# Two-layer graph attention with experts: half of the attention's transposes by a DMA crossbar transfer, and masked maxima of 1024 columns

## The chip, the cores and the metric

The kernel runs on the 8 cores of one Trainium2 chip. Each core computes 256 of the 2048 output rows, and every core computes the whole first layer for itself, so the cores don't exchange anything. The metric is the device time of the slowest core in microseconds (us). A core has TensorE (PE: matmuls and transposes, and PEld, its weight loads), VectorE (DVE), ScalarE (ACT), GpSimd (POOL), SyncE (SP, which here issues nearly all DMA transfers) and 16 DMA engines. TensorE writes to PSUM, 8 banks of 512 fp32 columns; VectorE and ScalarE read it; everything else is in SBUF.

## What is computed

Four steps on x (2048 x 128), each on the layer-normed x with the result added to x. The change touches the first only:

```python
q, k, v = x @ Wq.T + bq, x @ Wk.T + bk, x @ Wv.T + bv     # x: layer-normed, 2048 x 128
scores = q @ k.T / sqrt(128)
scores = where(adj > 0, scores, -9e15)                     # adj: 2048 x 2048 int32
x = x + elu(softmax(scores, axis=-1) @ v)
```

After it come a mixture of 8 experts (two of them weigh in for each token), a second attention over the same graph (each core for its own 256 rows), and a second mixture of experts.

## The kernel before

Rows are taken in 16 tiles of 128 (n = 0 to 15; in the code n = 4 g + u), keys in 16 blocks of 128, and two tiles make a pair. For each tile:

- SP loads the tile's row of `adj` (1 MB) into a ring of three (`adj_load`, L462). VectorE turns keys 0 to 1023 into an additive mask, GpSimd keys 1024 to 2047, in four pieces (`mask_columns`, L472). `adj_load` of tile n waits for both masks of tile n - 3.
- TensorE makes the scores in four chunks of 512 keys, each three float16 matmuls of split halves into PSUM bank 0 to 3 (`chunk_pe`, L497).
- VectorE adds the mask, writes `z` (fp32, a ring of two tiles) and takes the maximum, an instruction for each chunk (`masked_max0`, L518), then joins the four maxima (L522).
- ScalarE takes the exponential of 2048 columns in one instruction, with the row sum (`exp_act`, L530).
- TensorE transposes the exponentials in four quarters of four 128 x 128 blocks, fp32, into PSUM bank 4 or 5 (`turn_pe`, L541).
- `spill` drains each quarter twice: ScalarE writes the float16 rounding (the high half, L559), VectorE the float16 remainder (the low half, L554), both into `pT16`, a ring of two pairs.
- The values of the pair before are multiplied in float16 with the 256 rows of the pair, three matmuls a key block (`values_pe`, L581). They are spread behind the quarters' transposes: each quarter of an even or odd tile is followed by two of the 16 key blocks. `values_pe` waits for all drains of its pair at its first part.
- Once a pair is complete: `out_act` (L589), `turn_back_pe` (L596), `elu_act` (L610, L611), `elu_dve` (L617, L620).

The order on each engine is written out by hand: `attention_pe` (L996), `attention_dve` (L1042), `attention_act` (L1094). On TensorE the scores of tile n + 1 come ahead of the transposes of tile n. On VectorE the order in a tile is: the maxima of tile n + 1, the low halves of quarters 0 and 1, `elu_dve` (odd tiles), the inverse of the row sum, the mask of tile n + 2, the low halves of quarters 2 and 3. On ScalarE: `out_act` (even tiles), the four high halves, the exponential of tile n + 1, `elu_act` (even tiles). Some tiles carry other work too: `t_pe`, `t_act` and `t_dve` in tiles 2, 5 and 9, the weights' splits (L971, L977), and from tile 8 the first statistics, norm and gates of the expert stage.

In SP's queue (L1634 on) the adjacency loads stand in order, with the weights between them: `w1a` behind load 4, eight issues of `b1a` and some more (`b1b` to `gbias2`) behind load 6, eight of `w2a` behind load 8, and `w1b` and `w2b` behind load 15. The tail of the stage is the last pair: its values in four parts of four key blocks, with expert matmuls (`hidden_pe`) between them.

Of the kernel before, what the change touches and what calls it, by code (L numbers as in the profile page):

```python
# [17 lines left out]
CHUNKS = N // GW  # L18
EXPERTS = 8
# [15 lines left out]
def two_layer_graph_moe(nc, a, out):  # L35
# [4 lines left out]
    with ctx:  # L40
# [44 lines left out]
        w2b = sb("w2b", [P, EXPERTS * 2 * D])  # L85
        b1a = sb("b1a", [P, EXPERTS])
# [38 lines left out]
        bank = [ctx.enter_context(nc.psum_tensor(f"bank{i}", [P, GW], f32)) for i in range(8)]  # L125
# [315 lines left out]
        class Attention:  # L441

            def __init__(self, name):
                self.s = {k: sem(f"{name}_{k}") for k in (
                    "mask_made", "mask_made_gp", "spilled_hi", *(f"adj_loaded{r}" for r in range(ADJ_RING)), "scores_ready",
# [5 lines left out]
        QUARTERS = TILES // 4  # L451
# [24 lines left out]
        def mask_waits(A, g, u):  # L476
            n = GROUP * g + u
            return ((adj_loaded(A, n), 16 * (n // ADJ_RING) + 16),
                    (A.s["masked"], CHUNKS * (n - 1) if n >= OWN + 2 else 0))

# [21 lines left out]
        def scores_pe(pe, A, g, u):  # L502
            n = GROUP * g + u
            held(pe, (t_lo, g + 1))
            for c in range(CHUNKS):
                held(pe, (A.s["masked"], CHUNKS * (n - 1) + c + 1))
                chunk_pe(pe, A, n, c)
# [3 lines left out]
        def masked_max0(dve, A, g, u):  # L511
            n, w = GROUP * g + u, u % 2
            held(dve, (A.s["mask_made"], n + 1), (A.s["turned"], QUARTERS * (n - 1)),
                 (A.s["exp_done"], n - 1), (A.s["max_negated"], n - 1))
            for c in range(CHUNKS):
                held(dve, (A.s["scores_ready"], CHUNKS * n + c + 1),
                     (A.s["mask_made_gp"], n + 1 if c >= CHUNKS // 2 else 0))
                dve.tensor_tensor_reduce(z[:, w, c * GW:(c + 1) * GW], bank[c][:, :],  # L518
                                         mask_of(n)[:, c * GW:(c + 1) * GW], 1.0, -3.0e38,
                                         ALU.add, ALU.max, mx4[:, w, c:c + 1]).then_inc(A.s["masked"], 1)  # L520
            held(dve, (A.s["masked"], CHUNKS * (n + 1)))
            dve.tensor_reduce(neg_max[:, w:w + 1], mx4[:, w, :], AX.X, ALU.max, negate=True)\  # L522
# [13 lines left out]
        def turn_pe(pe, A, g, u, q):  # L536
            n = GROUP * g + u
            held(pe, (A.s["exp_done"], n + 1),
                 (A.s[f"spilled{q % 2}"], 2 * n + q // 2))
# [7 lines left out]
        def spill(eng, who, A, g, u, quarters=range(QUARTERS)):  # L547
            n, pair = GROUP * g + u, 2 * g + u // 2
            for q in quarters:
                src = bank[4 + q % 2][:, :].rearrange("p (j i) -> p j i", i=P)  # L550
                keys, rows = slice(4 * q, 4 * q + 4), slice((u % 2) * P, (u % 2 + 1) * P)
                if who == "dve":
                    held(eng, (A.s["spilled_hi"], QUARTERS * n + q + 1))
# [3 lines left out]
                held(eng, (A.s["turned"], QUARTERS * n + q + 1),  # L557
# [1377 lines left out]
```

## Time and profile before

| | |
|---|---|
| time, median of 3 runs | 253.18 us (253.08 to 254.01) |
| span of the profiled execution, slowest core | 250.1 us (8 cores: 247.5 to 250.1) |
| exponentials of the 16 tiles start | 21.15 to 130.4 us |
| TensorE, VectorE, ScalarE, GpSimd busy | 91%, 79%, 62%, 49% of the span |
| HBM read | 21.35 MB |

The span runs from the first to the last instruction of the core. The profiled execution's whole device time isn't listed beside its span; the median time is 3.1 us longer than that span. "Idle before" in a row is the time for which the engine stood still ahead of that instruction, and the arrow names what it waited for.

### The profile page before, as it was taken

What the parts mean: (1) busy time and instruction counts of PE and PEld (TensorE: products, weight loads), DVE (VectorE), ACT (ScalarE), POOL (GpSimd) and SP (SyncE); (2) the same over time, 40 slices, a digit from 0 to 9 for tenths busy, and PEclk for the clock granted to TensorE, in tenths of its full rate; (3) what the DMA queues carried; (4) which work ended last, traced back from release to release, by engine and by line L of the source; (5) the groups of instructions that cost most, each with busy time, mean ns of one, the idle gap of its engine ahead of it and who ended that gap; (6) DMA issues with size and microseconds to landing.
All of it is one profiled execution on the core that took longest, in us unless ns stands there. A gap on an engine that the chain in (4) does not pass through costs nothing.

```text
span 250.1 us, 4808 instructions; the slowest of 8 cores (247.5 to 250.1 us)
## 1 busy us (share of the span) xinstructions
PE 228.8 (91%) x1545; PEld 161.1 (64%) x1545; DVE 196.4 (79%) x619; ACT 155.5 (62%) x274; POOL 123.2 (49%) x173
## 2 busy tenths in 40 slices
PE   2899879999999998999998889899999969799896
PEld 1556547886777776777786755454555533598695
DVE  2979999888989899998977637989499766764544
ACT  3645777557676776777657775644747635872451
POOL 3879998666567799767001250263754260300100
PEclk9999999999999999999999999999999998999999
DMA  6886875598542525880000000000000000000000
GB/s 171 254 276 198 257 204 132 176 237 180 169 157 88 169 94 168 272 234 1 3 0 0 3 1 0 0 3 0 3 3 1 0 0 0 4 0 3 0 0 21
DMA packets 8845, 21.77 MB, mean 87 GB/s; under 512 B 2635, under 2 KB 6390, under 8 KB 6518
## 3 DMA queue, kind: packets, MB, share of 16 engines
q1 hardware_dynamic: 8528, 21.22, 29.2%
q10 hardware_dynamic: 294, 0.26, 0.4%
q8 instruction: 12, 0.20, 0.3%
q14 instruction: 11, 0.09, 0.1%
HBM read 21.35 MB, written 0.13 MB: 86 GB/s over the span
## 4 chain that ended last, share of the span: by engine, by line
PE 42%; issue 20%; DVE 18%; POOL 10%; ACT 6%; DMA 2%; SPq 0%; DVEq 0%; POOLq 0%; ACTq 0%
PE bank L497 8%; PE bank L581 7%; PE bank L541 6%; DVE z L518 4%; POOL mask_slot L472 4%; PE bank L1525 3%; PE bank L1613 3%; PE bank L855 2%; DVE pT L554 2%; PE bank L1588 2%; DMA x<-in_x 2%; DVE hid_ring L845 2%; POOL gm_e L729 2%; POOL x L800 2%; PE bank L825 2%
## 5 line engine op out<-in xcount | busy, mean ns | idle before, releaser
L472 POOL TENSOR_SCALAR mask_slot<-slotA 128x256 bf16<-128x256 int32 x56 | 65.8, 1175 | 21.1 <-DVE mx L518 17.9
L559 ACT ACTIVATE pT<-bank 128x512 f16<-128x512 f32 x64 | 38.0, 597 | 29.8 <-PE bank L541 29.5
L581 PE MATMUL bank<-pT,v 128*128 128x256 f16 x384 | 51.4, 273 | 0.0
L554 DVE TENSOR_TENSOR pT<-bank,pT 128x512 f16<-128x512 f32 x64 | 42.9, 685 | 9.4 <-ACT pT L559 8.4
L497 PE MATMUL bank<-xT,tT 128*128 128x512 f16 x192 | 44.4, 381 | 0.0
L541 PE MATMUL bank<-ident,z 128*128 128x128 f32 x256 | 38.4, 274 | 4.0 <-DVE pT L554 3.2
L581 PEld LDWEIGHTS bank<-pT,v 128*128 128x128 f16 x384 | 37.4, 98 | 3.8
L541 PEld LDWEIGHTS bank<-ident,z 128*128 128x128 f32 x256 | 29.6, 141 | 9.9 <-issue 5.1
L518 DVE CUSTOM_DVE_ANT_0 z<-bank,mask_slot 128x512 f32<-128x512 f32 x56 | 35.2, 684 | 0.6
L855 PE MATMUL bank<-hid_ring,w2a 128*128 128x512 f32 x64 | 33.7, 611 | 0.8 <-DVE hid_ring L845 0.8
L530 ACT ACTIVATE z<-z,neg_max 128x2048 f32<-128x2048 f32 x16 | 31.9, 1993 | 0.0
L497 PEld LDWEIGHTS bank<-xT,tT 128*128 128x128 f16 x192 | 18.9, 99 | 19.7 <-issue 0.8
L832 ACT ACTIVATE hid_ring<-bank,b1a 128x512 f32<-128x512 f32 x32 | 21.9, 688 | 15.2 <-PE bank L825 15.0
L845 DVE TENSOR_TENSOR hid_ring<-hid_ring,bank 128x512 f32<-128x512 f32 x32 | 21.0, 678 | 7.4 <-PE bank L838 7.4
L825 PE MATMUL bank<-xT,w1a 128*128 128x512 f16 x72 | 20.2, 391 | 0.0
L729 POOL TENSOR_TENSOR gm_e<-euler,gm_max 128x4 f32<-128x4 f32 (+1 forms) x5 | 4.8, 955 | 29.6 <-DVE gm_max L687 29.6
L855 PEld LDWEIGHTS bank<-hid_ring,w2a 128*128 128x128 f32 x64 | 12.2, 194 | 5.3 <-DVE hid_ring L845 1.7
L825 PEld LDWEIGHTS bank<-xT,w1a 128*128 128x128 f16 x72 | 9.5, 147 | 5.4 <-issue 3.7
L800 POOL TENSOR_TENSOR x<-x,pre_xn 128x128 f32<-128x128 f32 x16 | 8.8, 580 | 6.7 <-DVE gate_terms L747 6.5
L244 ACT ACTIVATE xT<-bank 128x512 f16<-128x512 f32 (+1 forms) x8 | 4.6, 570 | 8.9 <-PE bank L234 8.9
L472 POOL TENSOR_SCALAR mask_own<-slotA 128x256 bf16<-128x256 int32 x8 | 9.1, 1142 | 1.6 <-DMA slotA<-in_adj 1.2
L472 DVE TENSOR_SCALAR mask_slot<-slotA 128x1024 bf16<-128x1024 int32 x14 | 9.7, 695 | 0.0
(226 smaller groups left out, 355.2 us busy)
## 6 DMA issues: line engine op xcount, KB each, us to landing
slotA<-in_adj SPq DMA_DIRECT2D x16, 1024.0 KB, 6.3
x<-in_x SPq DMA_DIRECT2D x4, 256.0 KB, 5.4
w1b_raw<-in_w1b SPq DMA_DIRECT2D x1, 1024.0 KB, 8.9
w2b<-in_w2b SPq DMA_DIRECT2D x1, 1024.0 KB, 11.9
raw<-in_w1a SPq DMA_DIRECT2D x1, 512.0 KB, 7.3
w2a<-in_w2a SPq DMA_DIRECT2D x8, 64.0 KB, 5.5
raw<-in_wqkv ACTq DMA_DIRECT2D x1, 192.0 KB, 3.3
b1a<-in_b1a SPq DMA_DIRECT2D x8, 0.5 KB
```

The costliest lines, as they stand in the source:

```text
L472: return eng.tensor_scalar(mask_of(n)[:, cols], adj_slot[:, n % ADJ_RING, cols], 0.0, MASKED, ALU.is_le, ALU.mult)
L497: mm = pe.matmul(bank[c][:, :], tT[:, s, bass.ts(n, P)], xT[:, c, t, :], start=k == 0, stop=k == 2)
L518: dve.tensor_tensor_reduce(z[:, w, c * GW:(c + 1) * GW], bank[c][:, :], mask_of(n)[:, c * GW:(c + 1) * GW], 1.0, -3.0e38, ALU.add, ALU.max ...
L530: act.activation(z[:, u % 2, :], z[:, u % 2, :], ACT.Exp, bias=neg_max[:, w:w + 1], accum_out=rowsum[:, u:u + 1]).then_inc(A.s["exp_done"], 1)
L541: mm = pe.transpose(bank[4 + q % 2][:, j * P:(j + 1) * P], z[:, u % 2, :][:, (4 * q + j) * P:(4 * q + j + 1) * P], ident[:, :])
L554: eng.tensor_tensor(pT16[:, u // 2, keys, 1, rows], src, pT16[:, u // 2, keys, 0, rows], ALU.subtract).then_inc(A.s[f"spilled{q % 2}"], 1)
L559: eng.activation(pT16[:, u // 2, keys, 0, rows], src, ACT.Copy).then_inc(A.s["spilled_hi"], 1)
L581: mm = pe.matmul(bank[6 + w][:, 0:PAIR * P], v16[:, j, s, :], pT16[:, w, j, t, :], start=j == 0 and n == 0, stop=j == TILES - 1 and n == 2)
L825: mm = pe.matmul(bank[b][:, :], w1a_units[:, s, :, e], turned_x(pre, i, g)[:, t, :], start=n == 0, stop=n == 2)
L832: act.activation(hid[e % H_RING], bank[e % HIDDEN_BANKS][:, :], ACT.Gelu, bias=b1a[:, e:e + 1], scale=1.0 / WSCALE).then_inc(fired, 1)
L845: dve.tensor_tensor(hid[e % H_RING], hid[e % H_RING], bank[SPREAD_BANKS[g % 2]][:, :], ALU.mult)\
L855: pe.matmul(out_bank[:, :], w2a[:, e, :], hid[e % H_RING], start=False, stop=e == EXPERTS - 1)\
```

## The change

Keys 0 to 1023 (quarters 0 and 1) go the old way: transposed by TensorE, drained by `spill`. Keys 1024 to 2047 go another way:

- `stage_hi_act`: ScalarE copies the 1024 exponentials of the tile from `z` to float16, in SBUF, directly behind the exponential. `stage_lo_dve`: VectorE writes the float16 remainder beside it. The staging buffer `side` is the second half of `hid_ring` and holds two tiles (512 KB each), high and low half of a block side by side.
- `cross_sp`: SP issues one DMA crossbar transpose of the tile's 16 blocks of 128 x 128 float16 elements, from `side` to `pT16`. The crossing of tile n stands ahead of adjacency load n + 5 in SP's queue; the last five stand behind load 15, ahead of `w1b`.
- `values_pe` waits for the drains of keys 0 to 1023 at its first part and for the two crossings at its third quarter (key block 8).
- `stage_hi_act` of tile n waits for crossing n - 2, which reads the same half of `side`.

The number of drains falls to two a tile for each engine. The values' 16 key blocks are now spread over four parts of a pair (four blocks behind each remaining transpose). Banks 0 to 3 become one PSUM tensor, and the masked maxima are two instructions of 1024 columns, each of which waits for two chunks and releases both.

```diff
+        side = hid_ring[:, H_RING // 2:H_RING, :].bitcast(f16).rearrange("p (w h) (t i) -> p w (h t) i", w=2, i=P)\
+            .rearrange("p w (t s) i -> p w t s i", s=2)
...
-        bank = [ctx.enter_context(nc.psum_tensor(f"bank{i}", [P, GW], f32)) for i in range(8)]
+        score_banks = ctx.enter_context(nc.psum_tensor("score_banks", [P, N], f32))
+        bank = [score_banks[:, i * GW:(i + 1) * GW] for i in range(CHUNKS)]
+        bank += [ctx.enter_context(nc.psum_tensor(f"bank{i}", [P, GW], f32)) for i in range(CHUNKS, 8)]
...
         def masked_max0(dve, A, g, u):
             n, w = GROUP * g + u, u % 2
-            held(dve, (A.s["mask_made"], n + 1), (A.s["turned"], QUARTERS * (n - 1)),
-                 (A.s["exp_done"], n - 1), (A.s["max_negated"], n - 1))
-            for c in range(CHUNKS):
-                held(dve, (A.s["scores_ready"], CHUNKS * n + c + 1),
-                     (A.s["mask_made_gp"], n + 1 if c >= CHUNKS // 2 else 0))
-                dve.tensor_tensor_reduce(z[:, w, c * GW:(c + 1) * GW], bank[c][:, :],
-                                         mask_of(n)[:, c * GW:(c + 1) * GW], 1.0, -3.0e38,
-                                         ALU.add, ALU.max, mx4[:, w, c:c + 1]).then_inc(A.s["masked"], 1)
...
+            held(dve, (A.s["mask_made"], n + 1), (A.s["turned"], TURNS * (n - 1)),
+                 (A.s["staged_lo"], n - 1), (A.s["exp_done"], n - 1), (A.s["max_negated"], n - 1))
+            for h in range(SWEEPS):
+                cols = slice(h * SWEEP_W, (h + 1) * SWEEP_W)
+                held(dve, (A.s["scores_ready"], CHUNKS * n + (h + 1) * CHUNKS // SWEEPS),
+                     (A.s["mask_made_gp"], n + 1 if h >= SWEEPS // 2 else 0))
+                dve.tensor_tensor_reduce(z[:, w, cols], score_banks[:, cols], mask_of(n)[:, cols], 1.0, -3.0e38,
+                                         ALU.add, ALU.max, mx4[:, w, h:h + 1]).then_inc(A.s["masked"], 1)
...
+        def stage_hi_act(act, A, n):
+            held(act, (A.s["exp_done"], n + 1), (A.s[f"crossed{n % 2}"], 16 * (n // 2)))
+            act.activation(staged(n)[:, :, 0, :], z[:, n % 2, SIDE_COLS].rearrange("p (t i) -> p t i", i=P), ACT.Copy)\
+               .then_inc(A.s["staged_hi"], 1)
+
+
+        def stage_lo_dve(dve, A, n):
+            held(dve, (A.s["staged_hi"], n + 1))
+            dve.tensor_tensor(staged(n)[:, :, 1, :], z[:, n % 2, SIDE_COLS].rearrange("p (t i) -> p t i", i=P),
+                              staged(n)[:, :, 0, :], ALU.subtract).then_inc(A.s["staged_lo"], 1)
+
+
+        def cross_sp(sp, A, n):
+            rows = slice((n % 2) * P, (n % 2 + 1) * P)
+            held(sp, (A.s["staged_lo"], n + 1), (A.s["out_ready"], n // 2 - 1))
+            sp.dma_start_transpose(pT16[:, (n // 2) % 2, SIDE:TILES, :, rows].rearrange("p t s i -> p (t s) i"),
+                                   staged(n).rearrange("p t s i -> p (t s i)")).then_inc(A.s[f"crossed{n % 2}"], 16)
...
         def values_pe(pe, A, pair, w, part, parts):
             if part == 0:
-                held(pe, (A.s["spilled0"], 2 * PAIR * (pair + 1)), (A.s["spilled1"], 2 * PAIR * (pair + 1)))
-
-
+                held(pe, (A.s["spilled0"], PAIR * (pair + 1)), (A.s["spilled1"], PAIR * (pair + 1)))
             step = TILES // parts
+            if part * step == SIDE:
+                held(pe, (A.s["crossed0"], 16 * (pair + 1)), (A.s["crossed1"], 16 * (pair + 1)))
...
                     if g == 0 and u == 0:
                         v_dve(dve, 1)
-                    spill(dve, "dve", A, g, u, (0, 1))
+                    spill(dve, "dve", A, g, u, (0,))
+                    stage_lo_dve(dve, A, GROUP * g + u)
...
-                    spill(dve, "dve", A, g, u, (2, 3))
+                    spill(dve, "dve", A, g, u, (1,))
...
                     if not (last and u == GROUP - 1):
                         exp_act(act, A, g + (u + 1) // GROUP, (u + 1) % GROUP)
+                        stage_hi_act(act, A, GROUP * g + u + 1)
                     if there and u % 2 == 0:
                         elu_act(act, A, pair, w)
...
+            LOADED_AHEAD = 5
             for n in range(TILES):
                 if n < 2:
                     sp.wait_ge(x_loaded[2 * n + 1], 16)
+                if n >= LOADED_AHEAD:
+                    cross_sp(sp, A, n - LOADED_AHEAD)
                 adj_load(sp, A, n)
...
+            for n in range(TILES - LOADED_AHEAD, TILES):
+                cross_sp(sp, A, n)
             sp.dma_start(w1b_raw[:, :], a["w1b"]).then_inc(w1b_loaded, 16)
```

In the code of the new kernel `QUARTERS` (4) is `TURNS` (2); `SIDE` is 8, the first key block that crosses.

## Rows read from the trace of the kernel before

**Rows 1.** The page, part 1: busy time, share of the span, instructions.

```profile
PE 228.8 (91%) x1545; PEld 161.1 (64%) x1545; DVE 196.4 (79%) x619; ACT 155.5 (62%) x274; POOL 123.2 (49%) x173
```

**Rows 2.** Windows cut at the exponentials' starts; columns in the first line.

```profile
core 0: us, PE busy (x) PEld busy (x) DVE busy (x) ACT busy (x) POOL busy (x), PEclk, DMA share, GB/s
21.00:42.00 21.00, 18.62 (x141) 12.73 (x139) 20.36 (x50) 14.90 (x23) 19.65 (x21) 1.00 0.77 215
...
56.20:63.80 7.60, 7.60 (x58) 5.63 (x56) 6.70 (x17) 5.89 (x12) 5.08 (x6) 1.00 0.67 151
63.80:71.00 7.20, 7.20 (x57) 5.54 (x55) 6.61 (x17) 4.67 (x8) 4.07 (x4) 1.00 0.45 146
...
92.80:101.00 8.20, 7.34 (x56) 5.44 (x55) 7.64 (x20) 5.45 (x10) 7.71 (x8) 1.00 0.49 136
...
123.20:130.40 7.20, 7.20 (x57) 5.55 (x55) 5.82 (x15) 4.67 (x9) 0.00 (x0) 1.00 0.00 0
```

**Rows 3.** Timeline of TensorE in tile 5: start, us, engine, line, out<-in, count.

```profile
56.19 2.75 PE L497 MATMUL bank<-xT,tT 128*128 128x512 f16 x12
58.78 0.60 PE L541 MATMUL bank<-ident,z 128*128 128x128 f32 x4
59.22 0.82 PE L581 MATMUL bank<-pT,v 128*128 128x256 f16 x6
59.87 0.60 PE L541 MATMUL bank<-ident,z 128*128 128x128 f32 x4
```

**Rows 4.** Timeline of VectorE in tiles 5, 9 and 11.

```profile
61.14 0.69 DVE L554 TENSOR_TENSOR pT<-bank,pT 128x512 f16<-128x512 f32 x1 [0.40 <-ACT pT L559]
61.75 0.41 DVE L617 SCALAR_TENSOR_TENSOR x<-post_xn,x 128x256 f32<-128x256 f32 x1
...
90.88 0.71 DVE L617 SCALAR_TENSOR_TENSOR x<-post_xn,x 128x256 f32<-128x256 f32 x1
...
101.73 1.21 DVE L977 SCALAR_TENSOR_TENSOR w1a<-raw,w1a 128x1024 f16<-128x1024 f32 x1
102.86 0.68 DVE L518 CUSTOM_DVE_ANT_0 z<-bank,mask_slot 128x512 f32<-128x512 f32 x1
```

**Rows 5.** Timeline of ScalarE: a 1024-column copy and a drain.

```profile
94.75 1.04 ACT L971 ACTIVATE w1a<-raw 128x1024 f16<-128x1024 f32 x1
...
95.96 0.59 ACT L559 ACTIVATE pT<-bank 128x512 f16<-128x512 f32 x1
```

**Rows 6.** Waits, 42 to 130 us: in total, times, the longest.

```profile
PE bank L541 <- DVE pT L554: 0.9, 1, 0.9
```

**Rows 7.** Page, parts 6 (KB each, us to landing) and 3 (packets, MB, share).

```profile
slotA<-in_adj SPq DMA_DIRECT2D x16, 1024.0 KB, 6.3
...
w2b<-in_w2b SPq DMA_DIRECT2D x1, 1024.0 KB, 11.9
raw<-in_w1a SPq DMA_DIRECT2D x1, 512.0 KB, 7.3
...
out<-x SPq DMA_DIRECT2D x1, 64.0 KB, 1.6
...
q1 hardware_dynamic: 8528, 21.22, 29.2%
```

**Rows 8.** SP's issues: the adjacency loads (ns), then `b1a` and `w2a` (start, us).

```profile
L465 SPq DMA_DIRECT2D slotA<-in_adj x16: 327/328/474, 6.5 to 99.9; - x16
...
36.53 5.18 SPq L1654 DMA_DIRECT2D b1a<-in_b1a  x8
...
48.89 5.07 SPq L1664 DMA_DIRECT2D w2a<-in_w2a  x8
```

**Rows 9.** Timeline of the tail: the last exponential's end, a drain, the last values.

```profile
132.29 0.19 ACT L530 ACTIVATION_READ_ACCUMULATOR z<-z,neg_max 128x1 f32 x1
...
133.39 0.62 ACT L559 ACTIVATE pT<-bank 128x512 f16<-128x512 f32 x1
...
142.34 2.78 PE L581 MATMUL bank<-pT,v 128*128 128x256 f16 x24
```

More of the change, by code:

```diff
@@ L18 @@
 CHUNKS = N // GW
+SWEEPS = 2
+SWEEP_W = N // SWEEPS
 EXPERTS = 8
@@ L444, in __init__ @@
                 self.s = {k: sem(f"{name}_{k}") for k in (
-                    "mask_made", "mask_made_gp", "spilled_hi", *(f"adj_loaded{r}" for r in range(ADJ_RING)), "scores_ready",
+                    "mask_made", "mask_made_gp", "spilled_hi", "staged_hi", "staged_lo", "crossed0", "crossed1", *(f"adj_loaded{r}" for r in range(ADJ_RING)), "scores_ready",
                     "masked", "max_negated", "exp_done", "turned", "spilled0", "spilled1", "inverted", "out_ready",
@@ L450, in two_layer_graph_moe @@
         STEPS = TILES // 2
-        QUARTERS = TILES // 4
+        TURNS = 2
+        SIDE = TILES // 2
+        SIDE_COLS = slice(SIDE * P, N)
         def mask_of(n):
@@ L543, in turn_pe, with staged, spill @@
             mm.then_inc(A.s["turned"], 1)
-        def spill(eng, who, A, g, u, quarters=range(QUARTERS)):
+        def staged(n):
+            return side[:, n % 2, :, :, :]
+        def stage_hi_act(act, A, n):
[11 more added lines that the diff above has]
+                                   staged(n).rearrange("p t s i -> p (t s i)")).then_inc(A.s[f"crossed{n % 2}"], 16)
+        def spill(eng, who, A, g, u, quarters=range(TURNS)):
             n, pair = GROUP * g + u, 2 * g + u // 2
@@ L556, in spill @@
                     continue
-                held(eng, (A.s["turned"], QUARTERS * n + q + 1),
+                held(eng, (A.s["turned"], TURNS * n + q + 1),
                      (A.s["out_ready"], pair - 1))
@@ L1015, in attention_pe @@
                         hidden_pe(pe, 0, 0, 1)
-                    for q in range(QUARTERS):
+                    for q in range(TURNS):
                         if q == 1 and old_there and u % 2 == 0:
@@ L1020, in attention_pe @@
                         if there:
-                            values_pe(pe, A, pair, w, QUARTERS * (u % 2) + q, PAIR * QUARTERS)
+                            values_pe(pe, A, pair, w, TURNS * (u % 2) + q, PAIR * TURNS)
                         if q == 1 and GROUP * g + u == EARLY_TURN:
@@ L1096, in attention_act @@
             exp_act(act, A, 0, 0)
+            stage_hi_act(act, A, 0)
             v_act(act, 1)
@@ L1105, in attention_act @@
                         v_act(act, 2 + u)
-                    for q in range(QUARTERS):
+                    for q in range(TURNS):
                         spill(act, "act", A, g, u, (q,))
```

17 lines of the change are left out of this document (8 added, 9 removed).

## The prediction

> **What bounds the kernel now.** I read the page first: TensorE is busy for 91% of the span, VectorE for 79%, ScalarE for 62% [rows 1]. A share of the span doesn't say what an edit inside one stage is worth, so the second view is the table of windows, cut at the starts of the exponentials, one row for each row tile of the attention, all at a granted clock of 1.00 [rows 2]. There are three kinds of tile. In 8 of the 12 between 42.1 and 130.4 us TensorE is busy without a gap (7.2 us of 7.2; 7.6 where it has a `t_pe` too) and VectorE has about 1 us to spare. In 4, between 85.1 and 116 us, where other work is put on VectorE, VectorE gives the pace (7.64 us of 8.20 in the longest). The first three (21 to 42 us) are VectorE's too (20.36 of 21.00). The waits say the same: between 42 and 130 us TensorE's transposes waited 0.9 us in all for a drained bank [rows 6]. So the stage has two nearly equal bounds, and a change must ease both. DMA moves 146 GB/s at 0.45 of its time in such a tile and is no bound now [rows 2].
>
> **Transposes leave TensorE.** The timeline of one tile gives its parts [rows 3]: twelve score matmuls take 58.78 - 56.19 = 2.59 us, one quarter (four transposes, then six value matmuls) 59.87 - 58.78 = 1.09, of which the transposes are 59.22 - 58.78 = 0.44. Four quarters and half of a pair's turning back (0.22) make 2.59 + 4.36 + 0.22 = 7.17, the 7.2 of the windows. Two quarters' transposes go: -0.88, which leaves 6.29. The values keep all their matmuls.
>
> **VectorE.** After a 512-column remainder the next instruction starts 0.61 us on (61.14 to 61.75), and the maxima are as long (0.68 us of busy time). A 1024-column remainder with two SBUF inputs, the form that `stage_lo_dve` uses, took 102.86 - 101.73 = 1.13 [rows 4]. So one wide instruction saves some 0.09 against two narrow ones: 0.18 for the maxima (between 0 and that: no row shows one that reads two banks) and 0.09 for the remainder, -0.27 a tile. Against this: an instruction with both inputs in SBUF is slowed beside a busy GpSimd. The same `elu_dve` form took 0.41 in one tile and 0.71 in another [rows 4], so the remainder may cost 1.13 to 1.96. I take 1.2, nearer to the row of its own shape, so the net is -0.2. Waiting for two chunks instead of one delays the first maximum by up to one chunk (0.65), and costs nothing where VectorE is late anyway.
>
> **ScalarE.** Two 0.59 us drains make way for one 1024-column copy, whose like took 1.04 [rows 5]: -0.14. But the copy stands directly behind the exponential and ahead of `elu_act` and the first drain. Queued behind it are that drain and then VectorE's `spill`, and with them `stage_lo_dve`. ScalarE is busy for 4.7 to 5.9 us of a tile [rows 2] and stays below the new floor, so I charge 0.1 a tile for the later order.
>
> **The compute sum.** In the 8 TensorE tiles the new floors are 6.29 for TensorE and 5.6 to 6.5 for VectorE (its busy time less 0.2), so close that two queues in program order can't hold both; I give back 0.2: 8 x (0.88 - 0.2) = 5.4. The 4 VectorE tiles and the first three gain 0.2 each: 1.4. The later order costs 8 x 0.1 = 0.8. That is 6.0 us gained if every crossing is on time.
>
> **What a crossing costs.** The trace has no crossbar transfer. Its 512 KB is bounded by the nearest rows [rows 7]. To landing: 1.6 us (a 64 KB store) to 11.9 (`w2b`, 1 MB, two loads ahead of it); the same bytes took 7.3 (`w1a`), the masks' 1 MB 6.3. I take 6.3, as nothing is read from HBM, plus 0.45 of issue. Engine time: a tile's adjacency load keeps 16 engines for 0.45 x 7.2 = 3.2 us [rows 2], so half the bytes are 1.6 us if bytes decide. If pieces decide it is far more: 16 blocks by 128 partitions are 2048 pieces of 256 B, and the kernel's 8528 packets took 29.2% of 16 engines x 250.1 us, 137 ns each, which makes 2048 x 137 / 16 = 17.5 us. I take the byte end, as those packets were mostly HBM reads of larger size, and keep the other for the range. SP's queue: an adjacency load takes 0.33 us of it and one of `b1a`'s small ones 0.65 [rows 8]; how long a crossing holds the queue is not in the trace.
>
> The Trainium skill (Advanced Engine Details and Errata, X-Bar Transpose (TRN2)) says that transposing DMAs run about as fast as plain ones, at 350 to 400 GB/s. By it the engine time would be an estimated 1.4 us, near the byte end; no run here shows it yet.
>
> **What waits for a crossing.** First, `stage_hi_act` of tile n+2 overwrites what crossing n reads. `stage_lo_dve` ends some 6.5 us after a tile's score matmuls start, and the copy two tiles on begins at 2 x 6.4 + 1.8, so a crossing has about 8 us from issue to landing; 6.75 fits with little over. Second, the values' third quarter reads it some 3 us later. Third, `adj_load(n)` now stands behind crossing n-5 in SP's queue. Its ring slot is free at about the time when that crossing can be issued, and mask tiles have several us of slack. But crossing 2 stands behind 9 us of small issues (`b1b` to `gbias2`, `b1a`'s 5.18 among them) and crossing 4 behind 5.07 us of `w2a` [rows 8]; I charge 1.0 us for both.
>
> **The tail.** Tile 15 has no next tile as cover. The last exponential ends at 132.5, the last pair's second half of values starts at 142.34, 9.8 us later [rows 9]. In the new order: copy 1.04, `elu_act` 0.9 (132.48 to 133.39), drain 0.6, remainder 0.65, `stage_lo_dve` 1.13: staged 4.3 us behind the exponential; plus 0.45 + 6.3 it has landed at 11.1, so TensorE waits 1.3 us (0 at 1.6 us of landing, 6.9 at 11.9). Nothing is saved there.
>
> **Sum.** -6.0 + 1.0 + 1.3 = -3.7 us. The profiled execution had a span of 250.1 us; the median of the runs, 253.18, is 3.1 more, and what lies around the span doesn't change. I forecast a span of 246.4 and a time of 249.5.
>
> **Rivals.** (a) *The crossing's rate becomes the bound*, the case that ends slower. If each one holds SP's queue for longer than 6.1 us (a tile less the adjacency issue), or the 16 engines for over 3.2 us while adjacency loads run (6.4 after), the stage runs at that pace. With a hold of 8 us: the first is staged at about 27 us, the last has landed at 27 + 16 x 8 + 2 = 157, against 142.3 when its values are wanted: +14.7, 268 us. By the packet end, 27 + 280 + 2 = 309, it would be some 420. For it: short pieces are dear in the rows. Against it: the DMA engines are idle for half of such a tile [rows 2]. The Trainium skill (VectorE: DVE Perf Modes, The three transpose paths) lists 1309 ns for a 128x128 16-bit block by the crossbar against 390 on TensorE; if the 16 blocks ran one after another at that price, an estimated 21 us a tile, this rival would hold at its far end.
> (b) *The rate is fine, the latency isn't.* With a ring of two, two tiles take the crossing's latency plus the 4.8 us between its landing and the next issue. At 9.5 us a tile is (9.5 + 4.8) / 2 = 7.15, the pace of before. What the VectorE tiles gain (1.4) stays, the tail waits 4.3 + 9.5 - 9.8 = 4.0: 255.8. At 8.5 a tile is 6.65, the gain 8 x 0.5 + 1.4 - 0.8, the tail 3.0 and the queue 1.0: 252.6, no change. For it: landing times of 7.3 and 11.9 stand in the trace [rows 7]. Against: those loads read HBM.
> (c) *The transposes weren't the bound after all*, as VectorE's dearer SBUF remainder (1.96) makes every tile VectorE's: 8 tiles gain nothing. This also ends within a microsecond or two of no change.
>
> **Chances.** Forecast 0.45; (b) at 8.2 to 9.2 us, or (c): 0.12, no change; (b) above: 0.15, near 256; (a): 0.28, from 258 up without a good upper end. About 0.5% (1.3 us) is what a measurement can tell from no change; so faster 0.45, same 0.12, slower 0.43. The likeliest case alone spans 246.5 to 251.5. The range goes from 246, where the crossing costs nothing in the tail and VectorE gives no gap, to 275, which takes in (b) and the half of (a) with holds below some 8.5 us.
>
> **What would show it.** Right: the starts of the exponentials come every 6.3 to 6.6 us between 42 and 85 us, TensorE stays gapless, crossings land within 8 us of issue, and the only new wait of size is a value matmul on a crossing in the tail. Wrong by (a): the issues of the crossings follow one another without a pause on SP's queue, or the DMA share is above 0.9, and ScalarE's copy waits for a DMA in each tile. By (b): the same wait with an idle SP queue. By (c): `stage_lo_dve` well above 1.3 us and VectorE gapless. The forecast rests most on the price of 6.75 us, which no row of this kernel shows.

## The result, and the profile after

The changed kernel takes 254.94 us (median of 12 runs) against 253.09 us for the kernel before: a ratio of 1.0068, with a 95% interval of 1.0038 to 1.0099. Forecast were 249.5 us and a gain. The measured loss is 0.7%, just past the 0.5% that the prediction took for no change. Some executions of every kernel here are slower by some per cent; the medians include them, the ratios and their intervals leave them out.

The profiled execution has a span of 252.2 us on its slowest core, 2.1 more than before (core 0 in both). Part 1 of its page answers to [rows 1]:

```profile
PE 217.3 (86%) x1417; PEld 147.2 (58%) x1417; DVE 191.1 (76%) x539; ACT 152.2 (60%) x258; POOL 125.4 (50%) x173
...
PEclk9999999989999999999999799999999997999999
DMA  6794899189998999894444850000000000000000
...
q1 hardware_dynamic: 41808, 29.61, 47.3%
```

The compute went as meant: TensorE is busy for 11.5 us less and VectorE for 5.3 us less. Neither shows in this core's span, so the difference is idle time. In the last lines the DMA engines, half idle before, are at 0.8 to 0.9 through nearly all slices of the attention, and queue 1 has 33,280 packets more. Windows of both kernels in the same 20 us stretches show where TensorE went idle. First the kernel before (columns: the stretch, its length, then busy us of PE, PEld, DVE, ACT, POOL with counts, granted clock, DMA share, GB/s):

```profile
40.00:60.00 20.00, 20.00 (x151) 15.10 (x150) 17.54 (x45) 14.29 (x23) 12.60 (x12) 1.00 0.70 168
60.00:80.00 20.00, 20.00 (x150) 15.06 (x149) 18.05 (x44) 14.28 (x25) 14.24 (x12) 1.00 0.41 131
```

Then the changed kernel:

```profile
40.00:60.00 20.00, 15.79 (x99) 10.70 (x98) 13.82 (x25) 11.20 (x14) 10.33 (x10) 0.91 0.70 160
60.00:80.00 20.00, 15.78 (x109) 10.67 (x108) 15.19 (x28) 10.68 (x17) 10.37 (x11) 1.00 1.03 198
80.00:100.00 20.00, 18.47 (x130) 12.62 (x127) 16.71 (x37) 14.61 (x27) 17.17 (x17) 1.00 1.08 277
```

TensorE, gapless before, stands still for 4.2 us in each of the first two stretches, and no compute engine is near its limit. The DMA share is 0.70 in the first of them and over 1.0 in the next two (a share over 1 can only mean that the times of packets overlap). Who waited is in the waits from 42 to 130 us (total, times, longest); before, the same view of core 0 had no wait on DMA, and 0.9 us on TensorE [rows 6]:

```profile
POOL mask_slot L481 <- DMA slotA<-in_adj: 19.2, 5, 8.0
ACT hid_ring L561 <- DMA pT<-hid_ring: 16.0, 6, 4.2
DVE pT L585 <- ACT pT L590: 10.8, 5, 3.7
ACT pT L590 <- PE bank L549: 10.2, 10, 2.4
```

Two waits on DMA, and behind them the compute engines waiting for each other. GpSimd waits for adjacency loads, which on this core it never had to between 42 and 130 us before (on three others once, for 2.3 to 3.4 us). ScalarE's copy (L561) waits for the crossing that still reads its half of `side`. What the transfers themselves waited for is in the timeline of SP's queue: start, and the us for which the issue holds the queue:

```profile
39.69 0.43 SPq L1689 DMA_DIRECT2D b1b<-in_b1b  x1
...
40.98 5.95 SPq L1691 DMA_DIRECT2D b1a<-in_b1a  x8
...
49.40 2.63 SPq L574 DMA_TRANSPOSE pT<-hid_ring  x1
52.13 0.51 SPq L474 DMA_DIRECT2D slotA<-in_adj  x1
52.69 6.40 SPq L574 DMA_TRANSPOSE pT<-hid_ring  x1
59.19 0.53 SPq L474 DMA_DIRECT2D slotA<-in_adj  x1
59.76 5.10 SPq L1701 DMA_DIRECT2D w2a<-in_w2a  x8
64.96 3.29 SPq L574 DMA_TRANSPOSE pT<-hid_ring  x1
68.35 0.52 SPq L474 DMA_DIRECT2D slotA<-in_adj  x1
68.97 8.31 SPq L574 DMA_TRANSPOSE pT<-hid_ring  x1
77.37 0.53 SPq L474 DMA_DIRECT2D slotA<-in_adj  x1
78.00 5.07 SPq L574 DMA_TRANSPOSE pT<-hid_ring  x1
...
106.27 1.64 SPq L574 DMA_TRANSPOSE pT<-hid_ring  x1
```

From 39.7 to 83 us the queue is never free. The small issues hold it for 9.7 us, `w2a` for 5.1, and each crossing for 2.6 to 8.3 us, not the 0.45 that I had taken. The one at 106.27, with no load left ahead of it, is short: 1.64 us. ScalarE and GpSimd in the same stretch (start, us, and in brackets the idle time before and its releaser):

```profile
70.70 1.06 ACT L561 ACTIVATE hid_ring<-z 128x1024 f16<-128x1024 f32 x1 [2.65 <-DMA pT<-hid_ring]
```

```profile
59.26 4.46 POOL L481 TENSOR_SCALAR mask_slot<-slotA 128x256 bf16<-128x256 int32 x4 [8.01 <-DMA slotA<-in_adj]
...
77.54 3.33 POOL L481 TENSOR_SCALAR mask_slot<-slotA 128x256 bf16<-128x256 int32 x3 [6.67 <-DMA slotA<-in_adj]
```

The mask at 59.26 needs load 7. That load was issued at 52.13; before, at 44.32. The small issues stood ahead of it before too (35.20 to 44.23 us). New are that load 6, behind crossings 0 and 1, went 4.3 us later (39.12 against 34.83), that the small issues took 0.6 longer, and that crossing 2 stands between with a hold of 2.6 us. The copy at 70.70 waits for crossing 4, which had been staged since 57.4 and was issued at 64.96, behind crossing 3's hold and `w2a`.

How the time splits: the last exponential starts at 131.39 us (before 130.40), and from there to the end are 120.8 us (before 119.7). The stage lost 1.0, the tail 1.1.

Core 0 is one of eight that run the same program, and the time is that of the slowest. The cores' spans are 243.4 to 252.2 us, before 247.5 to 250.1; their mean is 247.98, before 248.74. All eight show both waits, 13.9 to 19.2 us for the masks and 10.7 to 16.5 for the copy, but five of them (1, 2, 3, 4 and 7) start the last exponential 1.4 to 3.8 us earlier than before. So on the mean of the cores the change is a gain of 0.8 us where 3.7 were forecast, and what makes it a loss is that the cores lie further apart. No run shows why the same program spreads more.

### The profile page after: what moved, and what is told of

Same layout as the page of the kernel before. It is cut to its first block, busy times and chain, and to the rows that moved or that the text cites. A ratio compares the mean times of both kernels' runs of the same rounds, so it can differ in the third digit from the quotient of the medians.

```text
span 252.2 us, 4447 instructions; the slowest of 8 cores (243.4 to 252.2 us)
## 1 busy us (share of the span) xinstructions
PE 217.3 (86%) x1417; PEld 147.2 (58%) x1417; DVE 191.1 (76%) x539; ACT 152.2 (60%) x258; POOL 125.4 (50%) x173
## 3 DMA queue, kind: packets, MB, share of 16 engines
q1 hardware_dynamic: 41808, 29.61, 47.3%
## 4 chain that ended last, share of the span: by engine, by line
PE 20%; issue 19%; DMA 14%; DVE 12%; POOL 8%; SPq 8%; ACT 6%; DVEq 0%; ACTq 0%; POOLq 0%
DMA pT<-hid_ring 14%; SPq L574 3%; SPq L1691 2%; PE score_banks L1559 2%; PE bank L612 2%; PE score_banks L1622 2%; DVE hid_ring L876 2%; POOL mask_slot L481 2%; PE bank L1647 2%; POOL gm_e L760 2%; POOL x L831 2%; PE score_banks L886 1%; PE score_banks L856 1%; DVE pT L585 1%; ACT z L1398 1%
## 5 line engine op out<-in xcount | busy, mean ns | idle before, releaser
L481 POOL TENSOR_SCALAR mask_slot<-slotA 128x256 bf16<-128x256 int32 x56 | 66.7, 1192 | 24.4 <-DMA slotA<-in_adj 19.2
L506 PE MATMUL score_banks<-xT,tT 128*128 128x512 f16 x192 | 44.1, 379 | 2.8 <-DVE tT L417 1.6
L528 DVE CUSTOM_DVE_ANT_0 z<-score_banks,mask_slot 128x1024 f32<-128x1024 f32 x28 | 33.1, 1217 | 3.1 <-PE score_banks L506 3.0
L863 ACT ACTIVATE hid_ring<-score_banks,b1a 128x512 f32<-128x512 f32 x32 | 21.9, 688 | 17.1 <-PE score_banks L856 16.8
L506 PEld LDWEIGHTS score_banks<-xT,tT 128*128 128x128 f16 x192 | 18.4, 98 | 23.5 <-DVE tT L417 2.6
L585 DVE TENSOR_TENSOR pT<-bank,pT 128x512 f16<-128x512 f32 x32 | 21.8, 681 | 12.0 <-ACT pT L590 12.0
L590 ACT ACTIVATE pT<-bank 128x512 f16<-128x512 f32 x32 | 18.6, 601 | 13.7 <-PE bank L549 13.7
L561 ACT ACTIVATE hid_ring<-z 128x1024 f16<-128x1024 f32 x16 | 16.9, 1057 | 16.3 <-DMA pT<-hid_ring 16.0
L549 PE MATMUL bank<-ident,z 128*128 128x128 f32 x128 | 19.9, 280 | 2.0 <-ACT z L539 0.9
L856 PE MATMUL score_banks<-xT,w1a 128*128 128x512 f16 x72 | 19.6, 381 | 0.0
L567 DVE TENSOR_TENSOR hid_ring<-z,hid_ring 128x1024 f16<-128x1024 f32 x16 | 19.4, 1215 | 0.0
L886 PE MATMUL score_banks<-hid_ring,w2a 128*128 128x512 f32 x32 | 17.4, 633 | 0.0
```

The costliest lines, as they stand in the source:

```text
L481: return eng.tensor_scalar(mask_of(n)[:, cols], adj_slot[:, n % ADJ_RING, cols], 0.0, MASKED, ALU.is_le, ALU.mult)
L506: mm = pe.matmul(bank[c][:, :], tT[:, s, bass.ts(n, P)], xT[:, c, t, :], start=k == 0, stop=k == 2)
L528: dve.tensor_tensor_reduce(z[:, w, cols], score_banks[:, cols], mask_of(n)[:, cols], 1.0, -3.0e38, ALU.add, ALU.max, mx4[:, w, h:h + 1]).t ...
L549: mm = pe.transpose(bank[4 + q % 2][:, j * P:(j + 1) * P], z[:, u % 2, :][:, (4 * q + j) * P:(4 * q + j + 1) * P], ident[:, :])
L567: dve.tensor_tensor(staged(n)[:, :, 1, :], z[:, n % 2, SIDE_COLS].rearrange("p (t i) -> p t i", i=P), staged(n)[:, :, 0, :], ALU.subtract) ...
L585: eng.tensor_tensor(pT16[:, u // 2, keys, 1, rows], src, pT16[:, u // 2, keys, 0, rows], ALU.subtract).then_inc(A.s[f"spilled{q % 2}"], 1)
```

## The experiments

Times are medians; each ratio is against the kernel before, measured beside it (252.4 to 253.2 us). The theory going in: the compute saving of some 6 us or more is there, and the place of the other transfers in SP's queue ate it.

**Both groups of issues moved out of the way.**

```diff
-                if n == 6:
+                if n == 2:
                     for dst, name in ((b1b[:, :], "b1b"), (b2b[:, :], "b2b"), (acol[:, :], "acol")):
...
-                if n == 8:
-                    for k in range(EXPERTS):
...
             for n in range(TILES - LOADED_AHEAD, TILES):
                 cross_sp(sp, A, n)
+                if n == 11:
+                    for k in range(EXPERTS):
+                        sp.dma_start(w2a[UNITS * k:UNITS * (k + 1), :, :],
```

> The changed kernel, with the small issues (b1b to gbias2) moved from behind adjacency load 6 to behind load 2, and the eight of w2a from behind load 8 to behind crossing 11. Nothing else changes. Theory Q (SP's queue): in the changed kernel crossing 2 stands behind 9.7 us of small issues (39.7 to 49.35 us) and crossing 4 behind 5.1 us of w2a, and loads 7 to 10 behind the crossings, so the copy of tiles 4 to 9 waits for crossings (16.0 us on core 0) and GpSimd's masks for loads (19.2 us). With the order mended both waits fall below 5 us each, the tiles 4 to 8 go back from 8 us to 6.6 us, and the time is 4 to 6 us below the changed kernel's 254.9: 249.5. Theory R (rate of the 16 DMA engines, share above 1.0 between 60 and 100 us): loads and crossings want more than the engines give whatever the order, the waits only shift; 253.5 to 255. Theory L (a staging ring of two is too short for a landing of 5 to 10 us): 253 to 254, the copy's wait stays above 10 us.

Measured: 243.81 us, 0.9633 [0.9599, 0.9668]: 11.1 us below the changed kernel. Its waits, and L574 on SP's queue (holds in ns, min/median/max):

```profile
POOL mask_slot L481 <- DMA slotA<-in_adj: 4.2, 4, 1.7
ACT hid_ring L561 <- DMA pT<-hid_ring: 3.1, 3, 2.1
```

```profile
L574 SPq DMA_TRANSPOSE pT<-hid_ring x16: 1939/3492/5812, 27.8 to 126.1; - x16
```

And its windows:

```profile
40.00:60.00 20.00, 18.35 (x134) 13.38 (x134) 18.22 (x33) 14.38 (x21) 15.36 (x14) 1.00 1.10 260
60.00:80.00 20.00, 19.92 (x143) 14.17 (x142) 19.41 (x38) 15.38 (x23) 15.84 (x13) 1.00 1.09 243
80.00:100.00 20.00, 19.58 (x140) 13.81 (x139) 19.77 (x43) 15.81 (x28) 18.89 (x22) 1.00 1.00 235
```

The waits on DMA are down from 35.2 us to 7.3, TensorE and VectorE are both near 20 of 20 from 60 us on, and the crossings still hold the queue for 3.5 us at the median. So a dear crossing by itself doesn't cost the gain. The order is worth 11.1 us, where the prediction had charged 1.0 and the expectation had 4 to 6. On the mean of the cores it is 9.9 us (238.05 against 247.98).

**The same moves in the kernel before.** The edit is the one above, with `w2a` directly ahead of `w1b`.

> The control of e1_moved: the kernel before (no crossing, narrow maxima), with the same move of the small issues behind load 2, and w2a behind load 15. In the kernel before nobody waits for a load between 42 and 130 us, so theory Q (the order of SP's queue matters only because crossings stand in it) expects no change: 253.0 within 0.7. If the move pays by itself (loads 7 and 8, issued at 44 and 49 us, come earlier), it would be 1 us or more below, and the gain of e1_moved would be in part that of the move alone.

Measured: 252.82 us, 1.0002 [0.9983, 1.0021]. Nothing. The order matters only in the kernel with crossings. That kernel's tiles are shorter too, and no run has the shorter tiles without crossings.

**One move at a time.** First the small issues alone, then `w2a` alone.

```diff
-                if n == 6:
+                if n == 2:
                     for dst, name in ((b1b[:, :], "b1b"), (b2b[:, :], "b2b"), (acol[:, :], "acol")):
```

> The changed kernel with only the small issues moved (b1b to gbias2, behind load 2), w2a left behind load 8. They held crossing 2 for 9.7 us, w2a holds crossing 4 for 5.1 us. If each of the two costs by its length: two thirds of the 11 us that e1_moved gained, 247.5. If the late start of crossing 2 is what puts the loads out of step for good: nearly all, 245. If w2a's is the one that counts: 251 or more.

Measured: 250.02 us, 0.9902 [0.9879, 0.9926].

```diff
-                if n == 8:
-                    for k in range(EXPERTS):
...
+                if n == 11:
+                    for k in range(EXPERTS):
```

> The changed kernel with only w2a moved (behind crossing 11) and the small issues left behind load 6. e8_small_only gave 250.0 and e1_moved 243.8, so w2a's move is worth 6 us once the small issues are gone. If the two delays simply add: 255 - 6 = 249. If the loads and crossings, once out of step, stay so whichever of the two did it (the 16 engines have nothing left to catch up with, share about 1.1): 252 to 254.

Measured: 249.73 us, 0.9875 [0.9829, 0.9921]. Each alone gives 4.9 and 5.2 us; together they give 11.1, so they nearly add up: one of them leaves no slack for the other. But the cost doesn't go by length. With 9.7 us of holds the small issues were expected to be worth two thirds of the gain (247.5 us); they are worth 4.9 us alone and 5.9 (249.73 - 243.81) as the second move, `w2a` with its 5.1 us of holds 5.2 and 6.2. What is left with `w2a` moved is one large wait of each kind, behind the small issues:

```profile
POOL mask_slot L481 <- DMA slotA<-in_adj: 11.9, 2, 10.2
ACT hid_ring L561 <- DMA pT<-hid_ring: 8.3, 2, 7.7
```

**Hold or traffic.** The order of the first experiment, and eight tiny issues where `w2a` used to be.

```diff
+                if n == 8:
+                    for k in range(8):
+                        sp.dma_start(idle[:, k, :], a["acol"]).then_inc(idle_loaded, 16)
```

> The order of e1_moved (small issues behind load 2, w2a behind crossing 11), with eight added issues of 1 KB each (128 rows of 8 bytes into a scratch tile that nobody reads) on SyncE's queue right behind load 8, where the changed kernel has w2a's eight. They hold the queue about as long as w2a's (some 0.65 us each, 5 us) and move 8 KB where w2a moves 512 KB (about 1.6 us of the 16 DMA engines, by 512 KB against the 3.2 us of a 1 MB load). Question: what makes w2a's place dear, its hold of the queue or its traffic. Theory (the hold, which pushes crossing 7 and load 9 back by 5 us each and the loads behind them with no slack to catch up): about the time with w2a in place and the small ones moved, 250.0 us (+6 on 243.8), GpSimd's waits on loads over 10 us against 4.2. Rival (the traffic): 244 us. Halfway between (246 to 248) would say that both count.

Measured: 247.17 us, 0.9721 [0.9651, 0.979]. The eight held the queue for 3.73 us, less than the 5 I had reckoned with:

```profile
55.70 3.73 SPq L1703 DMA_DIRECT2D idle<-in_acol  x8
```

They cost 3.4 us by the medians (2.2 by the two ratios) and moved 8 KB. So by these figures a hold of the queue is dear without bytes, about 0.6 to 0.9 us for each us held; the two intervals touch. `w2a` in its place cost 6.2 us (250.02 - 243.81) for 5.1 us of hold. The expectation had set 246 to 248 for both counting. Whether the rest of `w2a`'s price is its longer hold or its 512 KB isn't settled: this run's interval reaches from 244.1 to 247.6 us, that of the first experiment up to 244.8.

**Half the bytes, the order of the changed kernel.**

```diff
-            sp.dma_start_transpose(pT16[:, (n // 2) % 2, SIDE:TILES, :, rows].rearrange("p t s i -> p (t s) i"),
-                                   staged(n).rearrange("p t s i -> p (t s i)")).then_inc(A.s[f"crossed{n % 2}"], 16)
+            sp.dma_start_transpose(pT16[:, (n // 2) % 2, SIDE:SIDE + 4, :, rows].rearrange("p t s i -> p (t s) i"),
+                                   staged(n)[:, 0:4, :, :].rearrange("p t s i -> p (t s i)")).then_inc(A.s[f"crossed{n % 2}"], 16)
...
-                    mm = pe.matmul(bank[6 + w][:, 0:PAIR * P], v16[:, j, s, :], pT16[:, w, j, t, :],
+                    mm = pe.matmul(bank[6 + w][:, 0:PAIR * P], v16[:, j, s, :], pT16[:, w, j if j < SIDE + 4 else j - 4, t, :],
```

> The changed kernel with its own order of SP's queue, and half the bytes a crossing: only key blocks 8 to 11 of a tile cross, and the values of blocks 12 to 15 are made with those of 8 to 11 again, so the output isn't the reference's. All copies, remainders and matmuls stay. The two waits behind small issues and w2a are unchanged, but the engines' wanted time falls from 3.2 + 2.9 us a tile to 3.2 + 1.5. If the order of the queue alone were the cause: 252 to 255. If it is the order together with engines that have no time left to catch up: each delay is made good within two tiles, SP's holds stay below 3 us, 247 to 248.

Measured: 244.78 us, 0.9691 [0.9642, 0.974]. Its L574, and its windows:

```profile
L574 SPq DMA_TRANSPOSE pT<-hid_ring x16: 1217/1224/4706, 27.1 to 131.6; - x16
```

```profile
60.00:80.00 20.00, 17.03 (x109) 11.67 (x108) 15.63 (x29) 12.34 (x18) 12.88 (x12) 0.91 1.06 216
80.00:100.00 20.00, 19.57 (x140) 13.80 (x139) 19.77 (x44) 15.72 (x26) 18.05 (x21) 1.00 0.68 198
```

With every issue still in its bad place this is 10.2 us faster than the changed kernel, and 2 to 3 us below what was expected for engines with time to spare (247 to 248). So the order isn't the whole cause either: it takes both, the bad order and crossings of full size. Halving them cuts the engines' time and the hold alike (1.22 us at the median against 3.11), and no run separates the two. Here the stage still falls behind up to 80 us, but with a share of 0.68 the transfers then catch up, and TensorE is back at 19.57 of 20 (18.47 in the changed kernel).

**A plain copy in place of the crossbar.**

```diff
-            sp.dma_start_transpose(pT16[:, (n // 2) % 2, SIDE:TILES, :, rows].rearrange("p t s i -> p (t s) i"),
-                                   staged(n).rearrange("p t s i -> p (t s i)")).then_inc(A.s[f"crossed{n % 2}"], 16)
+            sp.dma_start(pT16[:, (n // 2) % 2, SIDE:TILES, :, rows].rearrange("p t s i -> p (t s) i"),
+                         staged(n).rearrange("p t s i -> p (t s i)")).then_inc(A.s[f"crossed{n % 2}"], 16)
```

> The changed kernel with a plain copy of the same 512 KB, from and to the same places, in place of the crossbar transpose: keys 1024 to 2047 of the weights are left unturned, so the output isn't the reference's. It measures what the crossbar itself costs, in SP's hold, engine time and landing. The pieces are the same (256 B), so if pieces set the price: 2.5 to 3 us of the 16 engines, a landing of 4 to 5 us, and a time within 2 us of the changed kernel. If the crossbar's own handling is dear: landing near 3 us, no hold above 1 us on SP, waits of the copy under 5 us, time 250 to 251.

Measured: 249.59 us, 0.9886 [0.9834, 0.9938], 5.3 us below the changed kernel. Its L574, and a stretch of its queue:

```profile
L574 SPq DMA_DIRECT2D pT<-hid_ring x16: 593/600/697, 28.3 to 133.8; - x16
```

```profile
68.45 0.65 SPq L574 DMA_DIRECT2D pT<-hid_ring  x1
69.19 5.17 SPq L474 DMA_DIRECT2D slotA<-in_adj  x1
...
95.84 0.34 SPq L474 DMA_DIRECT2D slotA<-in_adj  x1
```

The copy's own issue takes 0.60 us, but the load behind it is then held for up to 5.2 us, where a load alone takes 0.34. I read the hold as mostly the queue waiting for transfers ahead, which falls on whichever issue comes next; about 1 us of a crossing's hold is then its own (1.64 against 0.60). The time is that of the case of a dear crossbar (250 to 251); its landing near 3 us didn't come, it was 5.7.

**A staging ring of four.** First in the changed kernel, then with both moves.

```diff
-            return side[:, n % 2, :, :, :]
+            return side[:, n % 4, :, :, :]
...
-            held(act, (A.s["exp_done"], n + 1), (A.s[f"crossed{n % 2}"], 16 * (n // 2)))
+            held(act, (A.s["exp_done"], n + 1), (A.s[f"crossed{n % 4}"], 16 * (n // 4)))
```

> The changed kernel with a staging ring of four tiles (all of hid_ring) and a semaphore for each slot, so that stage_hi_act waits for crossing n - 4. Theory L: ScalarE's wait on crossings (16.0 us on core 0) goes, the stage's pace returns to 6.6 us a tile, 250. Theory Q: that wait goes, but the loads are as late as before and the values wait for the crossings of their pair instead; 253 to 254. Theory R: no gain, 254 to 255.

Measured: 249.92 us, 0.9864 [0.9822, 0.9906]. With room in the ring 5.0 us come back, of the 11.1 that the order is worth. That is the 250 of Theory L; Theory Q had expected 253 to 254, and missed. So of what the bad order costs, nearly half goes by way of the copy's wait for its half of the ring, and a deeper ring mends that part too.

> e1_moved with the staging ring of four of e4_ring4. In e1_moved ScalarE still waits 3.1 us for crossings and GpSimd 4.2 us for loads. If the copy's wait delays the stage: 1 to 2 us below 243.8, 242.5. If VectorE hides it, 243.5 to 244. If the crossings then run closer together and push the loads back: 245.

Measured: 243.02 us, 0.9619 [0.9578, 0.966], the fastest version of this study and 10.1 us faster than before. Against a ring of two in the same order (243.81) the gain of 0.8 us lies inside the intervals. The copy's wait is gone; part of it is on the masks instead, as loads and crossings share full engines:

```profile
POOL mask_slot L481 <- DMA slotA<-in_adj: 13.8, 7, 3.8
```

**Each crossing one load later**, with the ring of four and both moves.

```diff
-            LOADED_AHEAD = 5
+            LOADED_AHEAD = 6
```

> e5_both (243.0) with crossing n - 6 ahead of load n instead of n - 5, so that a load no longer waits for the crossing staged in the same tile. The loads' wait (13.8 us of GpSimd in e5_both) should fall below 8 us, the crossings land up to a tile later, which a ring of four allows. If GpSimd's late masks delay VectorE: 241.5 to 242.5. If they don't: 243. If the later crossings hold up the values: 244 or more.

Measured: 247.76 us, 0.978 [0.9727, 0.9834], 4.7 us slower than without by the medians, 4.1 by the ratios. Expected were 241.5 to 243, or 244 and more if the later crossings held up the values. In its trace the masks wait for no load, and the value matmuls wait 4.7 us for crossings (2.0 without), the sign of the last case; that this is the whole cause isn't shown. By its size the order of a load and the crossing beside it is worth about as much as one of the two moves.

**The maxima.** First the wide maxima alone in the kernel before, then the first experiment with narrow ones (`SWEEPS = 4`).

```diff
+        score_banks = ctx.enter_context(nc.psum_tensor("score_banks", [P, N], f32))
...
+                dve.tensor_tensor_reduce(z[:, w, cols], score_banks[:, cols], mask_of(n)[:, cols], 1.0, -3.0e38,
```

> The kernel before with the masked maxima in two instructions of 1024 columns, and no crossing. VectorE saves 0.14 to 0.18 us a tile (two narrow ones follow in 1.22 us, a wide one in 1.14 in the changed kernel's trace). It is the bound in 7 of 16 tiles, so 0 to 1.2 us below the kernel before: 252 to 253. If the coarser wait costs more than it saves, 253.5 to 254.

Measured: 252.22 us, 0.996 [0.9938, 0.9981]. A small gain of 1.0 us.

> e1_moved with the maxima in four instructions of 512 columns again. With the crossings on time VectorE is busy for 95 to 99% of the stage, so what an instruction less costs shows in full: 16 tiles by 2 x 0.08 = 1.3 to 2.2 us above e1_moved's 243.8, 245.5. If TensorE is still the bound in half of the tiles: 244.5.

Measured: 245.55 us, 0.9684 [0.9627, 0.974]: 1.7 us slower than with wide ones by the medians and 1.3 by the ratios, with intervals that overlap. The row of the wide form in the kernel with wide maxima alone, against 684 ns for each narrow one before (line, operation, shapes, count | busy us, mean ns):

```profile
L523 DVE CUSTOM_DVE_ANT_0 z<-score_banks,mask_slot 128x1024 f32<-128x1024 f32 x28 | 33.2, 1221 | 6.0 <-PE score_banks L501 6.0
```

## Why the prediction was wrong

The forecast was a span of 246.4 us; it was 252.2. Term by term, with the order mended (the first experiment, span 240.6 us, last exponential at 119.53) as the case in which crossings are nearly on time:

| term | forecast, us | measured, us | from |
|---|---|---|---|
| the stage with crossings on time | -6.0 | -10.9 | 119.53 - 130.40 |
| two groups of issues in SP's queue (with what they do to the tail) | +1.0 | +11.6 | spans, 252.2 - 240.6 |
| tail (clock, see below) | +1.3 | +1.4 | 121.1 - 119.7 |
| sum | -3.7 | +2.1 | 252.2 - 250.1 |

**The step that failed** is the one under "What waits for a crossing": "mask tiles have several us of slack ... I charge 1.0 us for both." The slack existed once, and in the kernel before it does hide 9 and 5 us of issues, as the moves there gave nothing. The mistake was to spend it again at each delay. It can only be used twice if the queue can run faster than the tiles in between. I had not added up SP's queue: a load and a crossing hold it for 0.5 + 3 to 5 us of a 6.6 us tile, and more when the engines are full. So of 15 us of other issues three quarters are passed on, by way of loads and crossings: both moves together measured 11 us.

**Two prices under it were too small.** The hold was "not in the trace", and I took 0.45 us; it was 1.64 us at the least and 3.1 at the median, up to 8.3. The engine time was taken as 1.6 us. Measured: 47.3% of 252.2 us less 29.2% of 250.1 is 46.3 us of all 16 engines, 2.9 us a crossing, with what the transfers beside it add. With 3.2 for a load that is 6.1 of 6.6 us, where the prediction reckoned with 4.8. Half the bytes removed the loss in the bad order. I take the full engines to be the condition for what the order cost; half-size crossings in the mended order, which would show it, were not run. The packet end of the bounds was far off: 33,280 packets more are 2080 a crossing, close to the pieces that I had counted, but 22 ns each, not 137.

**Rival (a)** said that the crossing's rate becomes the bound if it holds SP for over 6.1 us or the engines for over 3.2. The hold passed its limit in two crossings (6.40 and 8.31 us) and was 3.1 at the median; the engine time was 2.9 on average. The two together with the other issues filled the queue and the engines. Its far end fell. Its signs came in part: a queue without a pause from 39.7 to 83 us, a DMA share above 0.9, and the copy waiting for a DMA, in 6 tiles where the rival had it in each. It had the right resource and the wrong trigger: not the crossing by itself, but the crossing and all that stands between.

**Rival (b)**, latency with a ring of two, is a consequence here, but a large one. Its sign was a wait "with an idle SP queue"; the queue was busy. Crossings landed in 5.4 us at the median, below the 6.3 taken, and up to 10.3. A ring of four gives 5.0 us in the bad order and 0.8 in the good one. (Its sum for 9.5 us leaves out the 1.0 us for the queue that the sum for 8.5 us has.)

**Rival (c)** is refuted: it rested on a dearer remainder. `stage_lo_dve` took 1.215 us of busy time and never showed the feared 1.96:

```profile
L567 DVE TENSOR_TENSOR hid_ring<-z,hid_ring x16: 1211/1215/1217, 26.8 to 136.7; 128x1024 f16<-128x1024 f32 x16
```

**What held.** TensorE's new tile has the parts that were reckoned: 4 transposes 0.44 us, twelve value matmuls 1.31, twice, and the scores 2.6. A timeline of tile 5 after (start, us), against [rows 3]:

```profile
58.53 2.75 PE L506 MATMUL score_banks<-xT,tT 128*128 128x512 f16 x12
61.12 0.60 PE L549 MATMUL bank<-ident,z 128*128 128x128 f32 x4
61.56 1.47 PE L612 MATMUL bank<-pT,v 128*128 128x256 f16 x12
62.87 0.60 PE L549 MATMUL bank<-ident,z 128*128 128x128 f32 x4
```

The wide maximum starts the next instruction 1.14 to 1.16 us on, and one that reads two banks is no dearer. ScalarE's copy took 1.06, forecast 1.04.

**The tail came out by luck.** The term of 1.3 us stood for a wait for the last crossing. That wait didn't come: on core 3 the last crossing was issued at 132.2 us, and the values' second half started at 137.28 without a wait, so it had landed within 5.1 us, where 6.75 were reckoned. TensorE waited for a drain there, on core 0 as on core 3, and then the same 24 matmuls took 4.45 us on core 0 and 2.78 on core 3:

```profile
139.54 4.45 PE L612 MATMUL bank<-pT,v 128*128 128x256 f16 x24 [1.39 <-DVE pT L585]
...
133.79 2.78 PE L612 MATMUL bank<-pT,v 128*128 128x256 f16 x24 [1.39 <-DVE pT L585]
```

The difference is TensorE's clock: on core 0 it was granted at 0.62 from 139.5 to 144 us, which is mostly its lower level of 1.2 GHz, on core 3 at 1.00. Cores that keep 1.00 show the tail by itself, here core 1 of the kernel before and core 3 of the changed one, from the last exponential's start to the end:

```profile
130.06:248.10 118.04, 105.62 (x678) 71.69 (x675) 82.04 (x305) 68.83 (x127) 34.36 (x64) 1.00 0.01 2
```

```profile
125.63:243.40 117.77, 105.24 (x676) 71.53 (x673) 82.59 (x306) 68.62 (x126) 34.50 (x64) 1.00 0.10 29
```

So the tail neither gained nor lost (-0.3 us). The 1.1 us on core 0 and the 1.4 us of the table go with one fall of the clock more than core 0 had before. So 1.1 of the 2.1 us that the span grew come with the clock, and the other 1.0 is the stage's.

**The compute sum was too cautious.** With the order mended, the 8 TensorE tiles save 0.78 us each (forecast 0.68, less 0.1 for the later order), and the 4 that I called VectorE's save 0.77, not 0.2 (27.72 us from the exponential of tile 9 to that of tile 13, before 30.79); the first three tiles add 1.6. VectorE's busy time falls by 0.3 a tile, near the 0.2 reckoned. The 4 tiles were misread. TensorE has no gap in three of them, as in the other 8, and only in the fourth (92.8 to 101 us, 7.34 of 8.20) does it stand still:

```profile
85.10:92.80 7.70, 7.70 (x58) 5.61 (x56) 7.42 (x24) 6.16 (x15) 7.00 (x13) 1.00 0.44 138
...
101.00:108.60 7.60, 7.60 (x58) 5.73 (x57) 7.41 (x18) 5.99 (x13) 5.76 (x4) 1.00 0.93 307
108.60:116.00 7.40, 7.40 (x56) 5.51 (x55) 6.82 (x18) 4.69 (x9) 5.12 (x5) 1.00 0.40 105
```

So they had the transposes' time to gain too. VectorE, busy for 18.96 of 20 us between 80 and 100 us before, is busy for 19.77 there with the order mended.

**The rules of the Trainium skill.** The rule on which I weighed the engine time (the Trainium skill, Advanced Engine Details and Errata, X-Bar Transpose (TRN2): transposing DMAs as fast as plain ones, 350 to 400 GB/s) is near the measurement for landing, 5.4 to 5.9 us at the median against 5.7 for the plain copy of the same pieces. In engine time it isn't: 2.9 us against 2.3 (44.4% of 246.7 us less 73.0, by 16), and 512 KB in 2.9 us are 181 GB/s. Both figures hold what other transfers beside them add. The other price (the Trainium skill, VectorE: DVE Perf Modes, The three transpose paths: 1309 ns for a block) doesn't add up over blocks: 16 landed in 4.2 us at the shortest, where 16 times it would be 21.

## What to carry to other kernels

When a change adds transfers to a queue that carries others in a fixed order, make a budget of that queue per loop step as for any engine: the hold of each issue under load, not its shortest one, and the time of the 16 engines. If the budget is full, what was hidden before no longer is (here 15 us of other issues cost 11): move them to where the queue is still empty or the loop has ended. Slack between a load and its user can be spent once, unless the queue can catch up. And where the time is that of the slowest core, look at all cores before you explain a difference by one: here core 3 gained 4 us while core 0 lost 2.

## What the runs showed of the hardware

- The issue of a 512 KB crossbar transpose from SBUF to SBUF held SP's queue for 1.64 us with nothing ahead (1.22 at the least for half of it), 3.1 to 3.5 us at the median beside 1 MB loads, up to 8.31. A plain copy's issue took 0.60, and the load behind it up to 5.17 instead of 0.34.
- A small issue is not free either: eight of 1 KB held the queue for 3.73 us.
- Pieces of 256 B took 22 ns of an engine each, six times less than the 137 ns mean of the packets before.
- The granted clock of TensorE, a mean over its two levels (1.2 and 2.4 GHz), was 0.91 in the changed kernel between 40 and 60 us, where TensorE had been idle for 4.2 of 20 us, and 1.00 in the same stretch before, where it had no gap. The half-size crossings show 0.91 between 60 and 80 us, with 3.0 us idle. But 60 to 80 us in the changed kernel had as much idle time at 1.00, so idle time alone doesn't say when it falls.
- What a fall costs shows behind the last exponential, where every core has the same work. In the changed kernel cores at 1.00 all the way took 117.8 us from there to the end, cores with one fall 119.4, core 0 with two 120.8; before, 118.0 to 118.1 without and 119.6 to 119.7 with one. That is 1.4 to 1.7 us a fall. What the falls inside the attention cost wasn't measured.
